# A masked four-block Flamingo kernel: the last attention in one pass with a ScalarE copy for its maxima, masks built in setup, attention prologues loaded head by head

## The chip, the cores and the metric

The kernel runs on one core of one Trainium2 chip. The metric is device time in microseconds (us) of one execution. The kernel before has a median of 5430.07 us over three runs (5429.27 to 5433.93).

## The reference, cut to what matters

The model has 2048 tokens of 256 features, and a context of 1601 positions that serves as keys and values. Four blocks follow each other, each a cross attention and a feed-forward part, both added through a `tanh` gate:

```python
for L in (0, 1, 2, 3):
    x = x + tanh(g_xattn[L]) * xattn_L(layernorm(x), ctx)
    x = x + tanh(g_ffn[L])   * ffn_L(layernorm(x))
```

Attention 0 has 16 heads of 16 and two additive masks of -1e9: a causal one, and one on padded context positions (`v_mask`). Attention 1 has 8 heads of 32, attention 2 has 16 heads of 64. Attention 3 has 16 heads of 16, and takes its softmax over the heads of one pair of query and key, so every (query, key) pair needs a maximum and a sum over 16 scores. Its result goes through the output weights `Wo`.

## The kernel before, in words

**Phases.** The program is a row of phases. Each (`phase`, L63) is one block in which the five engines run their own instruction streams, joined by semaphores; at its end all engines meet and SyncE clears the semaphores.

**Start.** `setup` (L103) loads `x`, the context and the gates, and builds constants. Then `xattn_l0` normalises and projects to queries, keys and values, which go to scratch tensors in HBM as bf16 parts. After it `mask_tables` (L795) is a phase of its own: it loads the 1601 mask words as a row and as columns, and VectorE makes three bf16 parts of the padding row by a chain of dependent steps; GpSimd makes the causal tables.

**Attentions 0 to 2** share `attention` (L864). Four heads are a group. For each block of 512 queries the kernel first needs the maxima over the keys of 16 units (4 heads by 4 tiles of 128 queries), each in 4 chunks of keys: TensorE makes scores, VectorE reduces them (L1001, L1019, L1022). In the main loop these maxima are made for the next block beside the present one. Only for the first block a prologue phase (L1050 to L1103) does it alone. There SyncE loads the keys and queries of all four heads, one DMA for each product of parts; VectorE sets three rows of `k_st` to one (L1098), and with masks six rows of `q_st` (L1100), which has to be over before the query loads are issued; TensorE starts when all of it has landed.

**Attention 3** is `attention_over_heads` (L2269). Queries are taken in tiles of 128, keys in 13 tiles of 128 (the last has 65 rows). A unit is one query tile by one key tile with all 16 heads: 2048 score columns in two halves of 8 heads. A half fills two of PSUM's banks, and three such slots are used in turn, so of three units in a row the halves lie side by side in two (`together(u)`) and apart in one. A loop makes two passes of `Q_TILES = 8` query tiles, 104 units each; each pass is a phase, with two query loads at its start and stores of the last tile at its end.

The engines work on a unit `u` so:

- TensorE: 16 score matmuls (L2363), of which half `g` waits for the exponential of half `g - 3`; the maximum is subtracted by an accumulated matmul (L2374); and with a lag of three units the values (L2386).
- VectorE, in this order: the maximum of unit `u + 2`, then the normalisation of unit `u`, a reciprocal (L2450) and a multiplication (L2454). Side by side halves take one reduction (L2433). Halves that lie apart take two reductions, each as soon as its half is there, and a small one over the two results:

```python
for half in range(2):
    dve.wait_ge(s_psum, 2 * u + half + 1)
    dve.tensor_reduce(m_half[0:kw, half, :], half_unit(u, half).rearrange("p h q -> p q h"), AX.X, ALU.max)
...
dve.tensor_reduce(m, m_half[0:kw].rearrange("p a q -> p q a"), AX.X, ALU.max)
```

- ScalarE: two exponentials (L2418), one for each half. GpSimd: the sum over heads in four steps (L2471, L2475).

**Output of attention 3.** `out_l3` (L2485) loads `Wo` in a phase of its own (`load`, L291) and then multiplies (`linear`, L301).

Of the kernel before, what the change touches and what calls it, by code (L numbers as in the profile page):

```python
# [12 lines left out]
F32 = mybir.dt.float32  # L13
BF16 = mybir.dt.bfloat16
# [88 lines left out]
def setup(nc, C, A):  # L103

    with phase(nc, "loaded", "built", "cleared") as (block, loaded, built, cleared):
        @block.sync
        def _(sp):
            sp.dma_start(C.xT[:, :, :], A["xT"].rearrange("(c p) t -> p c t", p=P)).then_inc(loaded, 16)
            sp.dma_start(C.ctxT[:, :, 0:S], A["ctxT"].rearrange("(c p) t -> p c t", p=P)).then_inc(loaded, 16)
            sp.dma_start(C.gates[:, 0:4], A["g_xattn"].partition_broadcast(P)).then_inc(loaded, 16)  # L110
            sp.dma_start(C.gates[:, 4:8], A["g_ffn"].partition_broadcast(P)).then_inc(loaded, 16)
            sp.wait_ge(loaded, 64)

        @block.scalar
        def _(act):
            act.wait_ge(loaded, 64)
            act.activation(C.gates[:, :], C.gates[:, :], ACT.Tanh)

        @block.vector
        def _(dve):  # L120
            dve.memset(C.ctxT[:, :, S:T], 0.0)
            dve.memset(C.mean_w[:, :], 1.0 / D)
            dve.memset(C.ones32[:, :], 1.0)
            dve.memset(C.eps[:, :], LN_EPS)

        @block.gpsimd
        def _(pool):
            pool.memset(C.ident[:, :], 1.0).then_inc(cleared, 1)
            pool.memset(C.identb[:, :], 1.0).then_inc(cleared, 1)
            pool.memset(C.identh[:, :], 1.0).then_inc(cleared, 1)  # L130
            pool.memset(C.pick_block[:, :, :], 0.0).then_inc(cleared, 1)
            pool.wait_ge(cleared, 4)
            for m in (C.ident, C.identb, C.identh):
                pool.affine_select(out=m[:, :], in_=m[:, :], compare_op=ALU.is_equal, fill=0.0, base=0,
                                   pattern=[[-1, P]], channel_multiplier=1).then_inc(built, 1)

            pool.affine_select(out=C.pick_block[:, :, :], in_=C.pick_block[:, :, :], compare_op=ALU.not_equal,
                               fill=1.0, base=0, pattern=[[-32, TB], [0, P]], channel_multiplier=1).then_inc(built, 1)
# [652 lines left out]
class Masks:  # L791
    pass


def mask_tables(nc, C, A, held):  # L795


    M = Masks()

    def sb(name, shape, dt=F32):  # L800
        return tile(nc, held, name, shape, dt)

    M.pad_parts = sb("pad_parts", [P, 3, S], BF16)
    M.no_maxima = sb("no_maxima", [P, HG, TW], BF16)
    M.pad_col, M.pad_col2 = sb("pad_col", [P, KT]), sb("pad_col2", [P, KT])
    M.above = sb("above", [P, 3 * P + TW])
    M.below = sb("below", [P, P], BF16)
    M.neg_ident = sb("neg_ident", [P, 3, P], BF16)
    with ExitStack() as inner:
        row_i = tile(nc, inner, "row_i", [1, S], I32)  # L810
        pad_row, pad_left = tile(nc, inner, "pad_row", [1, S]), tile(nc, inner, "pad_left", [1, S])
        col_i = tile(nc, inner, "col_i", [P, KT], I32)
        with phase(nc, "ints_in", "step", "built") as (block, ints_in, step, built):
            mask = A["mask"]

            @block.sync
            def _(sp):
                sp.dma_start(row_i[:, :], mask.rearrange("(a s) -> a s", a=1)).then_inc(ints_in, 16)
                sp.wait_ge(step, 1)
                with nc.allow_non_contiguous_dma("1601 mask words, once"):  # L820
                    sp.dma_start(col_i[:, 0:KT - 1], mask[0:(KT - 1) * P].rearrange("(k p) -> p k", p=P)).then_inc(ints_in, 16)
                    sp.dma_start(col_i[0:KLAST, KT - 1:KT], mask[(KT - 1) * P:S].rearrange("(p k) -> p k", k=1)).then_inc(ints_in, 16)

            @block.vector
            def _(dve):
                dve.memset(col_i[:, :], 0).then_inc(step, 1)
                dve.wait_ge(ints_in, 48)
                dve.tensor_copy(pad_row[:, :], row_i[:, :]).then_inc(step, 1)
                dve.tensor_copy(M.pad_col[:, :], col_i[:, :]).then_inc(step, 1)
                dve.wait_ge(step, 3)  # L830

                dve.tensor_scalar(pad_row[:, :], pad_row[:, :], 1.0, NEG, ALU.subtract, ALU.mult).then_inc(step, 1)
                dve.tensor_scalar(M.pad_col[:, :], M.pad_col[:, :], 1.0, NEG, ALU.subtract, ALU.mult).then_inc(step, 1)
                dve.wait_ge(step, 5)
                dve.memset(M.no_maxima[:, :, :], 0.0)
                dve.tensor_copy(M.pad_parts[0:1, 0, :], pad_row[:, :]).then_inc(step, 1)
                dve.wait_ge(step, 6)
                dve.tensor_tensor(pad_left[:, :], pad_row[:, :], M.pad_parts[0:1, 0, :], ALU.subtract).then_inc(step, 1)
                dve.wait_ge(step, 7)
                dve.tensor_copy(M.pad_parts[0:1, 1, :], pad_left[:, :]).then_inc(step, 1)  # L840
                dve.wait_ge(step, 8)
                dve.tensor_tensor(M.pad_parts[0:1, 2, :], pad_left[:, :], M.pad_parts[0:1, 1, :], ALU.subtract)
                dve.tensor_scalar(M.pad_col2[:, :], M.pad_col[:, :], NEG, None, ALU.subtract)
                for n in range(3):
                    dve.tensor_scalar(M.neg_ident[:, n, :], C.identb[:, :], -NEG_PARTS[n], None, ALU.mult)

            @block.gpsimd
            def _(pool):
                pool.memset(M.above[:, :], 1.0).then_inc(built, 1)
                pool.memset(M.below[:, :], 1.0).then_inc(built, 1)  # L850
                pool.wait_ge(built, 2)

                pool.affine_select(out=M.above[:, :], in_=M.above[:, :], compare_op=ALU.is_gt, fill=0.0,
                                   base=-3 * P, pattern=[[1, 3 * P + TW]], channel_multiplier=-1).then_inc(built, 1)

                pool.wait_ge(built, 3)
                pool.tensor_scalar(M.above[:, :], M.above[:, :], -NEG, 0.0, ALU.mult, ALU.add)

                pool.affine_select(out=M.below[:, :], in_=M.below[:, :], compare_op=ALU.is_gt, fill=0.0,
                                   base=0, pattern=[[-1, P]], channel_multiplier=1).then_inc(built, 1)  # L860
    return M


def attention(nc, C, name, heads, dh, split, q_scr, k_scr, v_scr, m_scr, out, columns, masks=None,  # L864
# [80 lines left out]
    with ExitStack() as held:  # L945
# [104 lines left out]
        with phase(nc, "k_in", "q_in", "later_in", "m_out", "m_in", "smax_ready", "smax_done", "m_step", "mT_ready", "mrow_ready",  # L1050
                   "later_done", "cleared", "ones_set") as (
                block, k_in, q_in, later_in, m_out, m_in, smax_ready, smax_done, m_step, mT_ready, mrow_ready,
                later_done, cleared, ones_set):
# [1553 lines left out]
```

## Time and profile before

| | |
|---|---|
| median of three runs | 5430.07 us |
| profiled execution, its own time | 5429.43 us |
| its span, first to last instruction | 5427.7 us |
| mean granted TensorE clock | 0.886 of full speed |
| busy, share of the span | TensorE 81%, VectorE 67%, ScalarE 41%, GpSimd 32% |

The shares are averages over stages with different limits. A stage is read from the list of instructions in order of time: a line has the start, the time that the merged instructions take, engine, source line, operation, output and inputs, how many instructions are merged, and in brackets how long the engine had been idle and what ended that. The view by stretches has for each the busy time and, in brackets, the instructions of TensorE, its weight loads, VectorE, ScalarE and GpSimd, then the granted clock, the busy share of the DMA engines and GB/s.

### The profile page before, as it was taken

The page shows a single profiled execution, that of the slowest core. Times are in us where ns is not written, and L with a number is a line of the kernel's source. Part 1 is how long each engine was busy: PE and PEld are TensorE (multiplying, and loading weights), DVE is VectorE, ACT ScalarE, POOL GpSimd, SP SyncE. Part 2 cuts the span into 40 slices and gives each one's busy share as a digit, 9 for nine tenths or more (in the row PEclk, how much of TensorE's full clock was granted, in tenths as well). Part 3 has the DMA queues.
Part 4 walks back from the last instruction along what each step waited for, and adds up shares of the span by engine and source line. Part 5 has one row for each costly group of instructions (what it writes and reads, how often), then busy time and mean ns, then how long its engine had stood idle before and what let it go on. Part 6 is the DMA issues. An engine that isn't in the chain of part 4 may idle for free. (4 is left out here: it accounts for less than half of the span.)

```text
span 5427.7 us, 70923 instructions
## 1 busy us (share of the span) xinstructions
PE 4416.8 (81%) x26366; PEld 1862.8 (34%) x26378; DVE 3640.4 (67%) x5205; ACT 2201.7 (41%) x3349; POOL 1735.9 (32%) x1087
## 2 busy tenths in 40 slices
PE   5897997627899887797999899977996777677775
PEld 2232332313222235442222222234443444344443
DVE  6787787574777221246777677742227999799995
ACT  1676775202466422343555455521113333233331
POOL 0000000020000000003666566620005888688882
PEclk7899998869799898898999999988997877687777
DMA  4111010001200002233020202035001000000000
GB/s 127 27 29 20 19 31 26 0 0 57 43 16 8 22 4 93 92 142 83 20 51 20 51 21 51 20 130 78 23 2 33 9 6 9 9 8 6 9 6 21
DMA packets 198910, 193.57 MB, mean 36 GB/s; under 512 B 66603, under 2 KB 170475, under 8 KB 197944
## 3 DMA queue, kind: packets, MB, share of 16 engines
q1 hardware_dynamic: 194424, 180.86, 13.0%
q10 hardware_dynamic: 4160, 8.39, 0.4%
q8 instruction: 201, 3.29, 0.3%
q14 instruction: 125, 1.02, 0.1%
HBM read 122.71 MB, written 59.89 MB: 34 GB/s over the span
## 5 line engine op out<-in xcount | busy, mean ns | idle before, releaser
L1340 ACT ACTIVATE a2e_st<-ps,fp_cols 128x512 f32<-128x512 f32 (+1 forms) x832 | 534.0, 685 | 466.8 <-PE ps L1207 466.4
L2418 ACT ACTIVATE e_heads<-ps 128x1024 f32<-128x1024 f32 (+1 forms) x416 | 403.0, 1020 | 778.7 <-PE ps L2374 778.7
L1019 DVE TENSOR_REDUCE a2mx_part<-ps 128x1 f32<-128x512 f32 x1088 | 586.5, 569 | 186.6 <-PE ps L1001 185.7
L1136 POOL TENSOR_TENSOR a2acc<-a2acc,a2e_st 128x1536 f32<-128x1536 f32 (+1 forms) x176 | 619.8, 3521 | 263.0 <-ACT a2e_st L1340 260.7
L2471 POOL TENSOR_TENSOR sum_a<-e_heads 128x1024 f32<-128x1024 f32 (+1 forms) x208 | 489.1, 2351 | 545.4 <-ACT e_heads L2418 544.7
L2475 POOL TENSOR_TENSOR sum_a<-sum_a 128x512 f32<-128x512 f32 (+5 forms) x624 | 509.8, 817 | 48.9
L1207 PE MATMUL ps<-a2q_st,a2k_st 128*128 128x512 f16 (+3 forms) x1664 | 484.0, 383 | 14.3 <-issue 9.4
L1019 DVE TENSOR_REDUCE a0mx_part<-ps 128x1 f32<-128x512 f32 (+1 forms) x816 | 424.4, 565 | 102.3 <-PE ps L1001 98.6
L2454 DVE TENSOR_TENSOR e_heads<-e_heads,ps 128x2048 f32<-128x2048 f32 (+1 forms) x208 | 475.6, 2286 | 7.2
L2363 PE MATMUL ps<-q_heads,k_heads 96*128 96x128 bf16 (+1 forms) x3328 | 313.6, 254 | 195.9 <-ACT e_heads L2418 164.5
L1232 PE MATMUL ps<-a2e_st,a2v_st 128*64 128x512 f32 (+1 forms) x1664 | 448.8, 618 | 0.0
L1001 PE MATMUL ps<-a0k_st,a0q_st 102*128 102x512 bf16 x1088 | 355.7, 353 | 76.4 <-DMA a0q_st<-no_maxima 43.0
L2374 PE MATMUL ps<-max_top,neg_identb 128*128 128x512 bf16 (+1 forms) x832 | 296.0, 493 | 142.5 <-DVE max_top L2444 91.4
L1001 PE MATMUL ps<-a2k_st,a2q_st 128*128 128x512 f16 x1088 | 370.4, 346 | 34.1 <-DMA a2q_st<-scr_q 27.2
L2363 PEld LDWEIGHTS ps<-q_heads,k_heads 96*128 96x128 bf16 (+1 forms) x3328 | 237.8, 115 | 359.4 <-ACT e_heads L2418 312.3
L2433 DVE TENSOR_REDUCE max_top<-ps 128x128 bf16<-128x2048 f32 (+1 forms) x138 | 315.9, 2289 | 47.8 <-PE ps L2363 45.4
L1019 DVE TENSOR_REDUCE a1mx_part<-ps 128x1 f32<-128x512 f32 (+1 forms) x512 | 268.5, 569 | 96.0 <-PE ps L1001 90.9
L1207 PE MATMUL ps<-a0q_st,a0k_st 99*128 99x512 bf16 (+1 forms) x832 | 307.6, 390 | 26.1 <-issue 14.3
L416 POOL PARTITION_ALL_REDUCE fp_all<-fp_max x12 | 4.1, 388 | 1002.5 <-DVE fp_max L392 1002.5
L1340 ACT ACTIVATE a1e_st<-ps,fp_cols 128x512 f32<-128x512 f32 (+1 forms) x416 | 261.1, 686 | 129.6 <-PE ps L1207 128.8
L2386 PE MATMUL ps<-e_heads,v_heads 128*32 128x128 f32 x6656 | 294.7, 333 | 8.3 <-DVE e_heads L2454 8.3
L1342 ACT ACTIVATE a0e_st<-ps,pad_col 128x512 f32<-128x512 f32 x384 | 241.2, 687 | 102.0 <-PE ps L1207 101.1
(378 smaller groups left out, 6629.7 us busy)
## 6 DMA issues: line engine op xcount, KB each, us to landing
w<-in_L_ffn_w SPq DMA_DIRECT2D x16, 1024.0 KB, 7.4
a2q_st<-scr_q SPq DMA_DIRECT2D x54, 256.0 KB, 4.8
a2k_st<-scr_k SPq DMA_DIRECT2D x15, 800.5 KB, 11.2
a2v_st<-scr_v SPq DMA_DIRECT2D x5, 1664.0 KB, 18.8
scr_k<-k_part SPq DMA_DIRECT2D x32, 256.0 KB, 2.4
scr_q<-q_part SPq DMA_DIRECT2D x32, 256.0 KB, 2.4
scr_o<-a2on SPq DMA_DIRECT2D x32, 256.0 KB, 2.1
attended<-scr_o ACTq DMA_DIRECT2D x4, 2048.0 KB, 20.6
```

The lines of the kernel that those rows point to most:

```text
L1001: pe.matmul(C.ps[:, SMAX + count % SMAX_N, 0:chunk_cols(c)], q_st[0:max_rows, s % Q_SLOTS, 0, j, d * P:(d + 1) * P], k_st[0:max_rows, s // ...
L1019: last = dve.tensor_reduce(to, src, AX.X, ALU.max)
L1136: eng.tensor_tensor(a, first, e_st[0:kw, t % E_SLOTS, heads_, :], ALU.add).then_inc(mine, 1)
L1207: last = pe.matmul(to, k_st[0:r, s // TB, ch, j, ks], q_st[0:r, s % Q_SLOTS, ch, j, :], start=ch == 0, stop=ch == m_chunk)
L1232: last = pe.matmul(C.ps[64 * (j % 2):64 * (j % 2) + 64, PV + n, :], v[:, j, :], e[:, j, :], **flags)
L1340: last = act.activation(to, src, ACT.Exp, scale=exp_scale[0:kw, :])
L2363: last = pe.matmul(to[:, i, :], k_st[0:R, h, kt * P:kt * P + kw], q_st[0:R, n % 2, h, :], start=i % HG == 0, stop=True, skip_group_check=True)
L2418: act.activation(e_st[0:kw, u % E_SLOTS, HP * half:HP * half + HP, :], half_unit(u, half), ACT.Exp).then_inc(exp_done, 1)
L2433: dve.tensor_reduce(m, all_heads(u), AX.XY, ALU.max).then_inc(max_done, 1)
L2454: dve.tensor_tensor(e, e, r, ALU.mult).then_inc(p_done, 1)
L2471: pool.tensor_tensor(a, e[:, 0:8, :], e[:, 8:16, :], ALU.add).then_inc(sum_step, 1)
L2475: pool.tensor_tensor(a[:, 0:n, :], a[:, 0:n, :], a[:, n:2 * n, :], ALU.add).then_inc(sum_step, 1)
```

## The change

Five edits:

1. The masks are made in `setup`. Its loads are put in another order (gates, the mask row, `x`, the mask columns, the context), the vector chain of `mask_tables` runs there, and the phase `mask_tables` goes. A new table `with_padding` holds ones.
2. The prologues of attentions 0 to 2 load by head: for each head one DMA for each product of keys and of queries, and with masks three rows of padding, one DMA of zeros and one of ones. Each head has a semaphore, for which TensorE waits before the head's first unit. The fill of six rows of `q_st` goes; TensorE now waits for the fill of `k_st`. In attention 2 the second chunk of parts is loaded afterwards, as is what the other buffers need.
3. The last attention takes all 16 query tiles in one pass (208 units).
4. For a unit whose halves lie apart, ScalarE copies the first half to SBUF as bf16; VectorE takes the larger of that and the second half for each element, and reduces the 8 results.
5. `Wo` is loaded in the last attention, after the first two query loads; the phase for it goes.

```diff
@@ attention_over_heads
-Q_TILES = 8
+Q_TILES = 16
...
+                for to, from_ in later:
+                    sp.dma_start(to, from_).then_inc(later_in, 16)
...
+                def copy_half(u):
+                    kw = rows_of(u)
+                    act.wait_ge(s_psum, 2 * u + 1)
+                    act.activation(first_half[0:kw], half_unit(u, 0), ACT.Copy).then_inc(copied, 1)
+
+                if not together(1):
+                    copy_half(1)
                 for u in range(UNITS):
...
                         act.activation(e_st[0:kw, u % E_SLOTS, HP * half:HP * half + HP, :], half_unit(u, half),
                                        ACT.Exp).then_inc(exp_done, 1)
+                    if u + 2 < UNITS and not together(u + 2):
+                        copy_half(u + 2)
...
-                    for half in range(2):
-                        dve.wait_ge(s_psum, 2 * u + half + 1)
-                        dve.tensor_reduce(m_half[0:kw, half, :], half_unit(u, half).rearrange("p h q -> p q h"), AX.X,
-                                          ALU.max).then_inc(half_max, 1)
...
+                    dve.wait_ge(s_psum, 2 * (u + 1))
+                    dve.wait_ge(copied, apart_before(u) + 1)
+                    dve.tensor_tensor(m_pairs[0:kw], half_unit(u, 1), first_half[0:kw], ALU.max).then_inc(pairs_max, 1)
...
-                    dve.tensor_reduce(m, m_half[0:kw].rearrange("p a q -> p q a"), AX.X, ALU.max).then_inc(max_done, 1)
+                    dve.wait_ge(pairs_max, apart_before(u) + 1)
+                    dve.tensor_reduce(m, m_pairs[0:kw].rearrange("p h q -> p q h"), AX.X, ALU.max).then_inc(max_done, 1)
@@ attention, the prologue
-                load_k(sp, 0, 0, k_in)
...
-                    sp.wait_ge(ones_set, 2)
-                load_q(sp, 0, 0, q_in)
...
+                for j in range(HG):
+                    load_head(sp, k_st[:, 0], k_scr, 1, j, slice(0, S), head_in[j], 0)
+                    load_head(sp, q_st[:, 0], q_scr, 0, j, first, head_in[j], 0)
+                    if masks is not None:
                         for part in range(3):
+                            sp.dma_start(k_st[pad_at + part:pad_at + part + 1, 0, m_chunk, j, :],
+                                         masks.pad_parts[0:1, part, :]).then_inc(head_in[j], 16)
+                        sp.dma_start(q_st[m_row:pad_at, 0, m_chunk, j], masks.no_maxima[0:3, j, :]).then_inc(head_in[j], 16)
+                        sp.dma_start(q_st[pad_at:pad_at + 3, 0, m_chunk, j], masks.with_padding[0:3, j, :]).then_inc(head_in[j], 16)
...
             def _(pe):
+                pe.wait_ge(units_set, 1)
                 for u in range(UNITS):
+                    if u % TB == 0:
+                        pe.wait_ge(head_in[u // TB], 16 * head_loads)
...
             def _(dve):
-                dve.memset(k_st[m_row:m_row + 3, 0, m_chunk, :, :], split.unit).then_inc(ones_set, 1)
-                if masks is not None:
-                    dve.memset(q_st[m_row:pad_at + 3, :, m_chunk, :, :], 1.0).then_inc(ones_set, 1)
+                dve.memset(k_st[m_row:m_row + 3, 0, m_chunk, :, :], split.unit).then_inc(units_set, 1)
@@ setup, its order on SyncE
+                sp.dma_start(C.gates[:, 0:4], A["g_xattn"].partition_broadcast(P)).then_inc(gates_in, 16)
+                sp.dma_start(C.gates[:, 4:8], A["g_ffn"].partition_broadcast(P)).then_inc(gates_in, 16)
+                sp.dma_start(row_i[:, :], mask.rearrange("(a s) -> a s", a=1)).then_inc(ints_in, 16)
+                sp.dma_start(C.xT[:, :, :], A["xT"].rearrange("(c p) t -> p c t", p=P)).then_inc(loaded, 16)
+                sp.wait_ge(step, 1)
...
+                    sp.dma_start(col_i[:, 0:KT - 1], mask[0:(KT - 1) * P].rearrange("(k p) -> p k", p=P)).then_inc(ints_in, 16)
...
+                sp.dma_start(C.ctxT[:, :, 0:S], A["ctxT"].rearrange("(c p) t -> p c t", p=P)).then_inc(loaded, 16)
...
+                dve.wait_ge(ints_in, 48)
```

## Rows read from the trace of the kernel before

**Rows 1.** Busy time by engine in one stretch of the last attention, first pass.

```profile
4320.00:4520.00 200.00, 149.99 (x1826) 89.49 (x1826) 195.81 (x130) 70.50 (x75) 168.09 (x141) 0.79 0.04 9
```

**Rows 2.** Timeline of the last attention: a unit after an apart one, then one apart.

```profile
5104.47 2.29 DVE L2433 TENSOR_REDUCE max_top<-ps 128x128 bf16<-128x2048 f32 x1 [0.18 <-PE ps L2363]
...
5114.12 0.62 PE L2363 MATMUL ps<-q_heads,k_heads 96*128 96x128 bf16 x8 [0.74 <-ACT e_heads L2418]
...
5115.38 2.34 DVE L2438 TENSOR_REDUCE max_half<-ps 128x128 bf16<-128x1024 f32 x2
...
5117.76 0.42 DVE L2444 TENSOR_REDUCE max_top<-max_half 128x128 bf16<-128x256 bf16 x1
5118.10 0.95 DVE L2450 RECIPROCAL ps<-sum_a 128x128 f32<-128x128 f32 x1
```

**Rows 3.** Groups of instructions by line: count, busy us and mean ns, idle before.

```profile
L2418 ACT ACTIVATE e_heads<-ps 128x1024 f32<-128x1024 f32 (+1 forms) x416 | 403.0, 1020 | 778.7 <-PE ps L2374 778.7
...
L200 DVE TENSOR_TENSOR hT<-xT,ps 128x1024 f32<-128x1024 f32 x24 | 28.6, 1193 | 27.3 <-PE ps L171 27.3
```

**Rows 4.** Timeline, VectorE from the end of the first pass into the second.

```profile
4713.46 0.96 DVE L2450 RECIPROCAL ps<-sum_a 65x128 f32<-65x128 f32 x1 [1.92 <-POOL sum_a L2475]
...
4737.29 2.29 DVE L2433 TENSOR_REDUCE max_top<-ps 128x128 bf16<-128x2048 f32 x1 [20.56 <-PE ps L2363]
...
4742.86 1.23 DVE L2438 TENSOR_REDUCE max_half<-ps 128x128 bf16<-128x1024 f32 x1 [2.15 <-PE ps L2363]
...
4747.82 2.29 DVE L2433 TENSOR_REDUCE max_top<-ps 128x128 bf16<-128x2048 f32 x1 [3.28 <-PE ps L2363]
```

**Rows 5.** Timeline behind the last attention: the load of the output weights, then TensorE.

```profile
5345.88 0.41 SPq L297 DMA_DIRECT2D w_o<-in_L_xattn_Wo  x1
5349.86 0.50 PEld L312 LDWEIGHTS ps<-hT,w_o 128*128 128x128 f32 x2 [13.78 <-issue]
```

**Rows 6.** DMA issues of the first 160 us: count, KB each, us to landing.

```profile
xT<-in_xT SPq DMA_DIRECT2D x1, 2048.0 KB, 7.9
```

**Rows 7.** Timeline of the start.

```profile
13.34 0.21 ACT L117 ACTIVATE gates<-gates 128x8 f32<-128x8 f32 x1 [11.25 <-DMA gates<-in_g_ffn]
...
14.26 9.32 PE L673 MATMUL ps<-xT,mean_w 128*128 128x512 f32 x16 [14.26 <-PEq L69]
```

**Rows 8.** Timeline of the mask phase.

```profile
84.80 0.33 SPq L818 DMA_DIRECT2D row_i<-in_mask  x1
...
88.18 0.98 DVE L828 CAST pad_row<-row_i 1x1601 f32<-1x1601 int32 x1 [3.24 <-DMA col_i<-in_mask]
...
97.09 0.38 DVE L845 TENSOR_SCALAR neg_ident<-identb 128x128 bf16<-128x128 bf16 x3
```

**Rows 9.** Timeline of the prologue of attention 0.

```profile
98.12 2.69 SPq L972 DMA_DIRECT2D a0k_st<-scr_k  x6
...
99.53 5.39 DVE L1098 MEMSET a0k_st<- 3x6404 bf16 x1 [2.06 <-issue]
100.85 3.84 SPq L1076 DMA_DIRECT2D a0k_st<-pad_parts  x6
...
113.49 2.67 SPq L972 DMA_DIRECT2D a0q_st<-scr_q  x6
...
118.51 30.48 PE L1001 MATMUL ps<-a0k_st,a0q_st 102*128 102x512 bf16 x64 [42.99 <-DMA a0q_st<-no_maxima]
```

**Rows 10.** Timeline of the prologues of attentions 1 and 2.

```profile
1359.76 5.39 DVE L1098 MEMSET a1k_st<- 3x6404 f16 x1 [6.21 <-issue]
...
1368.75 1.61 PE L1001 MATMUL ps<-a1k_st,a1q_st 96*128 96x512 f16 x4 [17.42 <-DMA a1q_st<-scr_qh]
...
2440.59 5.39 DVE L1098 MEMSET a2k_st<- 3x6404 f16 x1 [6.43 <-issue]
2441.32 8.28 SPq L972 DMA_DIRECT2D a2q_st<-scr_q  x6
...
2459.11 1.60 PE L1001 MATMUL ps<-a2k_st,a2q_st 128*128 128x512 f16 x4 [27.16 <-DMA a2q_st<-scr_q]
```

More of the change, by code:

```diff
@@ L100, in bank @@
         return self.ps[:, b, :]
[L103 to L138, printed above, removed]
@@ new lines, with __init__, sb @@
+class Masks:
+    def __init__(self, nc, held):
+        def sb(name, shape, dt=F32):
+            return tile(nc, held, name, shape, dt)
+        self.pad_parts = sb("pad_parts", [P, 3, S], BF16)
+        self.no_maxima = sb("no_maxima", [P, HG, TW], BF16)
+        self.with_padding = sb("with_padding", [P, HG, TW], BF16)
+        self.pad_col, self.pad_col2 = sb("pad_col", [P, KT]), sb("pad_col2", [P, KT])
+        self.above = sb("above", [P, 3 * P + TW])
+        self.below = sb("below", [P, P], BF16)
+        self.neg_ident = sb("neg_ident", [P, 3, P], BF16)
@@ L788, in _ @@
                 Q.take_out_block(act, C, q_sems, TB - 1)
[L791 to L861, printed above, removed]
@@ L1047, in cut_maxima @@
             dve.tensor_copy(m_rows[:, :], mT).then_inc(mrow_ready, 1)
[L1050 to L1053, printed above, removed]
+        with phase(nc, "head_in0", "head_in1", "head_in2", "head_in3", "later_in", "m_out", "m_in", "smax_ready", "smax_done",
+                   "m_step", "mT_ready", "mrow_ready", "later_done", "cleared", "units_set") as (
+                block, head_in0, head_in1, head_in2, head_in3, later_in, m_out, m_in, smax_ready, smax_done,
+                m_step, mT_ready, mrow_ready, later_done, cleared, units_set):
+            head_in = (head_in0, head_in1, head_in2, head_in3)
+            first = slice(0, TW)
             @block.gpsimd
@@ L1081, in _ @@
+                for ch in range(1, len(chunks)):
+                    for j in range(HG):
+                        load_head(sp, k_st[:, 0], k_scr, 1, j, slice(0, S), later_in, ch)
+                        load_head(sp, q_st[:, 0], q_scr, 0, j, first, later_in, ch)
+                        later += 2 * len(chunks[ch])
                 load_q(sp, 1, 0, later_in)
                 load_v(sp, 0, 0, later_in)
+                later += q_loads + 1
+                if masks is not None:
+                    for part in range(3):
+                        sp.dma_start(k_st[pad_at + part:pad_at + part + 1, 1, m_chunk, :, :],
+                                     masks.pad_parts[0:1, part:part + 1, :].to_broadcast([1, HG, S])).then_inc(later_in, 16)
+                    for slot in range(1, Q_SLOTS):
+                        sp.dma_start(q_st[pad_at:pad_at + 3, slot, m_chunk], masks.with_padding[0:3]).then_inc(later_in, 16)
+                    later += 3 + Q_SLOTS - 1
@@ L1448, in xattn_l0 @@
     heads, dh = 16, 16
-    with ExitStack() as held:
-        w = tile(nc, held, "w_qkv", [P, 3, DC, D])
-        normalise_and_project(
-            nc, C, C.xT, SPLIT3, (w[:, 0], dh ** -0.5, None, W["q256"]), (w[:, 1], 1.0, None, W["k256"]),
-            (w[:, 2], heads, dh, 32, None, W["v0"]),
-            loads=[(w[:, n], features(A["L0_xattn_" + k])) for n, k in enumerate(("Wq", "Wk", "Wv"))])
-    with ExitStack() as held:
-        masks = mask_tables(nc, C, A, held)
+    with ExitStack() as kept:
+        masks = Masks(nc, kept)
+        setup(nc, C, A, masks)
+        with ExitStack() as held:
+            w = tile(nc, held, "w_qkv", [P, 3, DC, D])
+            normalise_and_project(
+                nc, C, C.xT, SPLIT3, (w[:, 0], dh ** -0.5, None, W["q256"]), (w[:, 1], 1.0, None, W["k256"]),
+                (w[:, 2], heads, dh, 32, None, W["v0"]),
+                loads=[(w[:, n], features(A["L0_xattn_" + k])) for n, k in enumerate(("Wq", "Wk", "Wv"))])
         attention(nc, C, "a0", heads, dh, SPLIT3, W["q256"], W["k256"], W["v0"], W["m"], C.hT, 32, masks)
@@ L2263, in _, with attention_over_heads @@
                                                  op0=ALU.mult, op1=ALU.add).then_inc(out_done, 1)
-Q_TILES = 8
-def attention_over_heads(nc, C, q_scr, heads_kv, out):
+Q_TILES = 16
+def attention_over_heads(nc, C, q_scr, heads_kv, out, later):
     heads, dh = 16, 16
@@ L2314, in together, with apart_before @@
                 return slot_of(u, 0) < slot_of(u, 1)
+            def apart_before(u):
+                return sum(not together(x) for x in range(u))
             def all_heads(u):
```

120 lines of the change are left out of this document (90 added, 30 removed).

## The prediction

> **What bounds the kernel now.** I read the busy time by stretches first. In the last attention VectorE is busy 195.81 of 200 us, GpSimd 168.09, ScalarE 70.50 [rows 1]: here what VectorE does is the time, and anything that ScalarE takes over from it is a gain. The reader is to see that the idle rest is 4.19 us over some 35 units. The timeline inside a unit [rows 2] then shows which of its steps an edit touches, and whether the data that a step needs are there when VectorE comes to it. The other four edits touch edges between stages, where no engine is the limit and a wait for loads or for a fill sets the start; there I read in the timeline which instruction starts last and what it waited for [rows 4, 5, 7 to 10].
>
> **The change part by part.**
>
> *Units whose halves lie apart.* Before, VectorE spends 2.72 us on such a maximum, from 5115.38 to 5118.10 [rows 2]: two reductions of 1024 elements in 2.34, a gap of 0.04, the small one of 0.42, and 0.08 of that is overlapped by the next instruction. Now it runs an elementwise maximum with one operand in PSUM and 1024 results, for which the nearest row has 1.19 [rows 3], the gap of 0.04, and one reduction of 1024 elements, of which each of the two had 1.21; less the overlap that is 1.19 + 0.04 + 1.21 - 0.08 = 2.36, so 0.36 less. Of 208 units 69 are apart in one pass (u = 1, 4, ... 205): 69 x 0.36 = 25, and I take 24. The reduction's operand is now 16 bit in SBUF, which no row of this size shows. At the rate of the small reduction, which has such an operand (0.42 for 256 elements), it would be 1.68 and the unit 2.83, 0.11 more than before: 8 lost. At half its price it would be 0.6, and 66 are gained. I stay with 1.21, since the 16 bit row shows no faster rate.
>
> The copy costs ScalarE 69 x 1.02 [rows 3]. It waits for scores that follow the exponentials of the unit two before, and what is queued behind it is the next unit's first exponential. That waited 778.7 / 208 = 3.74 us on average anyway [rows 3], against some 1 us of scores and 1.02 of copy; GpSimd and TensorE, who wait for the exponential, see nothing. It is hidden; uncovered it would be 69 x 1.02 = 70. GpSimd stays second: a unit that is 2% shorter brings its 168.09 of 200 to 86%. VectorE has a new wait: it now needs the second half before it begins. In the row those scores end at 5114.12 + 0.62 = 5114.74 and VectorE comes at 5115.38 [rows 2], so 0.64 are in hand there. Behind an apart unit, where the same chain was longer, VectorE came 0.18 early [rows 2]. I count nothing for it, and carry it as a rival.
>
> *One pass.* From the first pass into the second VectorE is idle 1.92 + 20.56 + 2.15 + 3.28 = 27.91 us [rows 4]: the last sum is awaited, the last tile is stored, queries are loaded, and the first units find no other work. In one pass the queries of tile 8 are loaded two tiles ahead, and these units wait as others do, some 0.12 each [rows 1], 0.4 in all. At the very start unit 1 loses the early reduction of its first half, 0.7. So -27, between -28 and -24.
>
> *Output weights.* Their phase stands between 5345.88 and TensorE's start at 5349.86 [rows 5]. Both of its ends are phase boundaries, of which one goes with it: -4.0. The 256 KB are now loaded under 1200 us of other work; they are queued ahead of nothing but the queries of tile 2, needed two tiles later.
>
> *Masks in setup.* The phase goes: from 84.80 to 98.12 [rows 8, 9], -13.3. Setup grows. It ended with the gates, which came last, at 13.34 + 0.21 [rows 7]. Now VectorE's mask chain ends it. Its columns are queued behind `x`, which took 7.9 us to land [rows 6]; issued as the fourth load at about 2.3, that is 10.2, and I put the columns at 11.5. The chain takes 88.18 to 97.09 + 0.38, 9.3 us [rows 8], with one fill in it that now goes ahead. So 20.8 instead of 13.55, 7.3 more: -6.0 net. If the columns don't wait for `x`, they land 3.4 after their issue (84.80 to 88.18 [rows 8]), the chain ends near 14.4 and the net is -12.5; if they also wait for the context, to 13.3, the net is -4.2.
>
> *Prologue of attention 0.* TensorE starts at 118.51 and its 64 matmuls take 30.48 at VectorE's pace, 7.6 a head, to 148.99 [rows 9]. Its start waits for two fills and then the query loads. Now the first fill alone counts (99.53 + 5.39 = 104.9), and each head needs 17 DMAs, 68 in all, on SyncE. Product loads were issued at 2.69 / 6 = 0.45 and padding rows at 3.84 / 6 = 0.64; the last query load was issued by 116.16 and all had landed 2.35 later [rows 9]. A head's DMAs have a quarter of the rows; I take 0.42 and 0.58: 12 x 0.42 + 5 x 0.58 = 7.9 a head. The fourth head is there at 98.12 + 4 x 7.9 + 2.35 = 132.1 and done at 139.7: -9. At 0.33 each (the mask row [rows 8]) the first head is there at 106.1, VectorE's pace counts and it is -12.5; at 0.64 each the fourth comes at 144 and it is +2.6. Behind these are the loads for later; the turned maxima, queued after them, need them out only at the end.
>
> The Trainium skill ("DMA: Bandwidth & Descriptors", sections "Anatomy of one DMA" and "Bandwidth") speaks against this edit: it gives each DMA a fixed cost of about 2.0 us and wants them batched to 1 MiB. Taken one after another, 68 would be 136 us by that page and the edit a loss of some 95 us. The trace does not agree for DMAs on one queue: six were issued in 2.69 us [rows 9], and the fixed cost shows once, in the 2.35 us behind the last.
>
> *Attentions 1 and 2.* The phases begin 1.41 before the fill (98.12 and 99.53 in attention 0 [rows 9]), at 1358.35 and 2439.18. TensorE did not wait for this fill, now it does: it ends at 1365.15 and 2445.98 [rows 10]. Head 0 needs 6 and 4 DMAs: at 0.45 and 2.35 to land, 1363.4 and 2443.3. So the fill ends last and TensorE starts 0.1 behind it: 1368.75 - 1365.25 = 3.5, and 2459.11 - 2446.1 = 13.0. At 1.38 a DMA, as six took behind 2.4 MB of keys (8.28 [rows 10]), it is 1369 and 2447: 0 and -12. I take -3.5 and -12.9.
>
> **The sum:** -24 - 27 - 4.0 - 6.0 - 9 - 3.5 - 12.9 = -86.4. The profiled execution took 5429.43 (span 5427.7), 0.64 below the median, so 5343.0 for it and 5343.7 for a median: I say 5343.
>
> **The rivals.**
>
> *A, the chain decides in apart units.* The old form reduced the first half while the second was on its way; after the second came it needed 1.21 + 0.04 + 0.42 - 0.08 = 1.59, the new form needs 2.36. If the chain from maximum to exponential to scores is late there, up to 0.77 x 69 = 53 us come back. For it: VectorE came early behind apart units [rows 2], and with less work it comes earlier everywhere. Against it: 0.64 in hand ahead of one, idle of 2% [rows 1]. With 0.5 us in each of 69, 35: 5378.
>
> *B, SyncE sets the prologues' pace:* 0.64 for each DMA in attention 0 (+2.6 for -9), and 1.38 in attentions 1 and 2 (0 and -12). That gives back 11.6 + 3.5 + 0.9 = 16: 5359.
>
> *C, the 16 bit reduction is fast:* 66 for 24, 5301. Against it is the small reduction's rate [rows 2].
>
> *D, slower than before: small DMAs wait for each other on SyncE's queue.* At x us a DMA the prologue of attention 0 ends 68x + 10 behind its start instead of 50.9, attention 1's 24x + 10 instead of some 42, attention 2 stays at -12. With the other -61 this is slower by 0.2% from x = 1.7. At 2.35, the time to land [rows 9], it is +119 + 24 - 12 - 61 = +70: 5500. For it: 1.38 was reached behind large loads [rows 10]; against it, 0.45 and 0.64 in the stage itself [rows 9]. The fixed cost in the Trainium skill ("DMA: Bandwidth & Descriptors", section "Anatomy of one DMA") would be this case.
>
> *E, the one pass does not save its 27* because TensorE, which has waits of its own there, or VectorE's order keeps the gap elsewhere, or two shortfalls come together: 5370 or more.
>
> **How the numbers follow.** Forecast 0.72, A 0.10, B 0.08, C 0.03, D 0.04, E 0.03. The forecast's own range, from the bounds of setup (-12.5 to -4.2), of the first prologue and of the apart units, is 5326 to 5362. The range 5322 to 5368 takes in B and leaves out A, C, D and part of E, just under 2 in 10. About 0.2% (11 us) is what a measurement of this kernel tells from no change. Only D is slower, 0.04; of E 0.02 may be within it; faster 0.94.
>
> **What would show it.** VectorE's elementwise maximum near 1.19 and the reduction near 1.21, x69; no idle of over 5 us between units; VectorE's idle ahead of apart units under 0.2. The prologues' first matmuls 11, 7 and 7 us behind their phase's start; TensorE's first matmul of the projection near 21.5 instead of 14.26. Wrong would be: DMA issues over 0.64 in the prologues, an idle of VectorE of 0.5 at each apart unit, ScalarE's exponentials waiting for the copy, or the mask columns landing after the context.

## The result, and the profile after

The changed kernel takes 5394.39 us (5392.1 to 5395.37, 4 runs), the kernel before 5430.41 beside it (4 runs as well): a ratio of 0.9933, interval 0.9921 to 0.9945. It is faster, as forecast, but by 36 us and not by 86; 5343 and the range 5322 to 5368 are missed. The profiled execution took 5393.45 (span 5391.7).

I read the groups of instructions by line first, since the forecast gave their durations. These are VectorE's and ScalarE's of the last attention (count, busy us and mean ns, idle before):

```profile
L2461 DVE TENSOR_REDUCE max_top<-ps 128x128 bf16<-128x2048 f32 (+1 forms) x139 | 317.6, 2285 | 15.1 <-PE ps L2384 14.2
L2470 DVE TENSOR_REDUCE max_top<-max_pairs 128x128 bf16<-128x1024 bf16 (+1 forms) x69 | 131.1, 1900 | 7.4 <-DVE max_pairs L2466 0.5
L2466 DVE TENSOR_TENSOR max_pairs<-ps,first_half 128x1024 bf16<-128x1024 f32 (+1 forms) x69 | 84.0, 1218 | 12.7 <-PE ps L2384 12.6
...
L2434 ACT ACTIVATE first_half<-ps 128x1024 bf16<-128x1024 f32 (+1 forms) x69 | 70.6, 1023 | 58.7 <-PE ps L2384 58.7
```

The elementwise maximum (L2466) is where it was put, 1.22. The reduction behind it (L2470) takes 1.90 instead of 1.21. In the timeline an apart maximum now lasts from 5084.96 to 5088.09, 3.13 us, where the three reductions of before lasted 2.72 [rows 2]:

```profile
5084.96 1.22 DVE L2466 TENSOR_TENSOR max_pairs<-ps,first_half 128x1024 bf16<-128x1024 f32 x1
...
5086.28 1.89 DVE L2470 TENSOR_REDUCE max_top<-max_pairs 128x128 bf16<-128x1024 bf16 x1
...
5088.09 0.95 DVE L2476 RECIPROCAL ps<-sum_a 128x128 f32<-128x128 f32 x1
```

VectorE still bounds the stage. The busy times of the same stretch as [rows 1] (PE, PEld, DVE, ACT, POOL, then granted clock, DMA share, GB/s) have it at 195.29 of 200:

```profile
4320.00:4520.00 200.00, 134.68 (x1783) 83.98 (x1780) 195.29 (x117) 80.32 (x84) 165.80 (x140) 0.86 0.03 7
```

For the edges I read the timeline. Setup, with the second column load's issue, the start of the mask chain and TensorE's first matmul:

```profile
3.06 4.88 SPq L138 DMA_DIRECT2D col_i<-in_mask  x1
...
11.79 0.98 DVE L157 CAST pad_row<-row_i 1x1601 f32<-1x1601 int32 x1 [6.49 <-DMA col_i<-in_mask]
...
21.02 1.19 PE L734 MATMUL ps<-xT,mean_w 128*128 128x512 f32 x1 [21.02 <-PEq L69]
```

The prologue of attention 0: the loads of its first head, the first matmuls of heads 0 and 1, and the fourth head's:

```profile
91.38 2.67 SPq L966 DMA_DIRECT2D a0k_st<-scr_k  x6
...
94.10 2.73 SPq L966 DMA_DIRECT2D a0q_st<-scr_q  x6
96.88 1.93 SPq L1074 DMA_DIRECT2D a0k_st<-pad_parts  x3
98.84 0.73 SPq L1076 DMA_DIRECT2D a0q_st<-no_maxima  x1
99.62 0.66 SPq L1077 DMA_DIRECT2D a0q_st<-with_padding  x1
100.32 2.73 SPq L966 DMA_DIRECT2D a0k_st<-scr_k  x6
...
101.47 7.22 PE L995 MATMUL ps<-a0k_st,a0q_st 102*128 102x512 bf16 x16 [19.24 <-DMA a0q_st<-with_padding]
...
110.25 2.07 PE L995 MATMUL ps<-a0k_st,a0q_st 102*128 102x512 bf16 x5 [1.55 <-DMA a0q_st<-with_padding]
...
128.00 7.15 PE L995 MATMUL ps<-a0k_st,a0q_st 102*128 102x512 bf16 x16 [1.75 <-DMA a0q_st<-with_padding]
```

The prologues of attentions 1 and 2, fill and first matmul:

```profile
1345.59 5.39 DVE L1112 MEMSET a1k_st<- 3x6404 f16 x1 [6.72 <-issue]
...
1351.04 1.63 PE L995 MATMUL ps<-a1k_st,a1q_st 96*128 96x512 f16 x4 [14.38 <-DVE a1k_st L1112]
...
2422.70 5.39 DVE L1112 MEMSET a2k_st<- 3x6404 f16 x1 [6.94 <-issue]
...
2428.16 1.63 PE L995 MATMUL ps<-a2k_st,a2q_st 128*128 128x512 f16 x4 [14.61 <-DVE a2k_st L1112]
```

And the ends of the last attention, with TensorE's start on the output weights. First the kernel after:

```profile
4090.92 2.29 DVE L2461 TENSOR_REDUCE max_top<-ps 128x128 bf16<-128x2048 f32 x1 [7.96 <-PE ps L2384]
...
5298.95 2.28 DVE L2480 TENSOR_TENSOR e_heads<-e_heads,ps 65x2048 f32<-65x2048 f32 x1
...
5303.29 0.60 ACT L2429 ACTIVATE o_heads<-ps 128x512 f32<-128x512 f32 x1 [10.48 <-PE ps L2407]
...
5312.64 12.68 PE L373 MATMUL ps<-hT,w_o_last 128*128 x22 [9.42 <-DVEq L378]
```

The same three rows of the kernel before (its TensorE start is in [rows 5]):

```profile
4120.57 2.29 DVE L2433 TENSOR_REDUCE max_top<-ps 128x128 bf16<-128x2048 f32 x1 [8.90 <-PE ps L2363]
...
5332.26 2.28 DVE L2454 TENSOR_TENSOR e_heads<-e_heads,ps 65x2048 f32<-65x2048 f32 x1
...
5336.60 0.60 ACT L2408 ACTIVATE o_heads<-ps 128x512 f32<-128x512 f32 x1 [10.47 <-PE ps L2386]
```

Each stage measured from its own start, before and after:

| stage, from where to where | before | after | change | forecast |
|---|---|---|---|---|
| start of the program to the first load of attention 0 | 98.12 | 91.38 | -6.7 | -6.0 |
| attention 0, that load to the end of the prologue's matmuls | 50.87 | 43.77 | -7.1 | -9 |
| attention 1, fill to first matmul | 8.99 | 5.45 | -3.5 | -3.5 |
| attention 2, fill to first matmul | 18.52 | 5.46 | -13.1 | -12.9 |
| last attention, first maximum to the end of the last multiplication | 1213.97 | 1210.31 | -3.7 | -51 |
| last output copy to TensorE on the output weights | 13.26 | 9.35 | -3.9 | -4.0 |

They sum to -38.0, the spans differ by 36.0; the other 2 lie in the stages between and were not broken down. The miss is one row: the last attention gave 3.7 of 51.

### The profile page after: what moved, and what is told of

Same layout as the page of the kernel before. It is cut to its first block and busy times, and to the rows that moved or that the text cites. A ratio compares the mean times of both kernels' runs of the same rounds, so it can differ in the third digit from the quotient of the medians.

```text
span 5391.7 us, 70743 instructions
## 1 busy us (share of the span) xinstructions
PE 4371.7 (81%) x26366; PEld 1851.5 (34%) x26378; DVE 3653.6 (68%) x5134; ACT 2269.0 (42%) x3417; POOL 1736.9 (32%) x1087
## 5 line engine op out<-in xcount | busy, mean ns | idle before, releaser
L2501 POOL TENSOR_TENSOR sum_a<-sum_a 128x512 f32<-128x512 f32 (+5 forms) x624 | 508.8, 815 | 48.9
L2395 PE MATMUL ps<-max_top,neg_identb 128*128 128x512 bf16 (+1 forms) x832 | 251.9, 432 | 185.0 <-DVE max_top L2470 126.5
L2461 DVE TENSOR_REDUCE max_top<-ps 128x128 bf16<-128x2048 f32 (+1 forms) x139 | 317.6, 2285 | 15.1 <-PE ps L2384 14.2
```

What stands on the lines that cost most here:

```text
L2461: dve.tensor_reduce(m, all_heads(u), AX.XY, ALU.max).then_inc(max_done, 1)
L2501: pool.tensor_tensor(a[:, 0:n, :], a[:, 0:n, :], a[:, n:2 * n, :], ALU.add).then_inc(sum_step, 1)
```

## The experiments

My theory was that the reduction of `max_pairs` is the whole miss: (1.90 - 1.21) x 69 = 48. That left open whether the one pass had given its 27, and why the reduction is slow: the 16 bit numbers (width), the 256 bytes from one read to the next (gap), or GpSimd's sums at the same time (contention).

**e1, the old maximum in one pass.**

```diff
-if u + 2 < UNITS and not together(u + 2):
-    copy_half(u + 2)
...
-dve.tensor_tensor(m_pairs[0:kw], half_unit(u, 1), first_half[0:kw], ALU.max).then_inc(pairs_max, 1)
...
-dve.tensor_reduce(m, m_pairs[0:kw].rearrange("p h q -> p q h"), AX.X, ALU.max).then_inc(max_done, 1)
+for half in range(2):
...
+    dve.tensor_reduce(m_half[0:kw, half, :], half_unit(u, half).rearrange("p h q -> p q h"), AX.X, ALU.max)...
...
+dve.tensor_reduce(m, m_half[0:kw].rearrange("p a q -> p q a"), AX.X, ALU.max).then_inc(max_done, 1)
```

> The changed kernel with the maximum of an apart unit as it was before: two half reductions out of PSUM (1.21 each) and the small one (0.42), no copy by ScalarE; one pass, the output weights, setup and prologues stay changed. Theory (the reduction of max_pairs is the whole miss): an apart maximum costs 2.72 instead of 3.13 us, 69 of them give 0.41 x 69 = 28, so 5394.4 - 28 = 5366. Rival (the copies also took stalls of VectorE away, whose idle time ahead of the together maxima fell from 47.8 to 15.1 us with the change): these come back, up to some 20 us, and the time is 5375 to 5386. A time of 5394 or more would say that the two ways cost the same and that the miss lies in the one pass.

5372.0, ratio 0.9893 (0.9877 to 0.991): 22 less than the whole change. So the new maximum is a loss by itself, and the change is better without it. It is 22 and not the 28 of one unit's rows times 69, since the form of e1 is not quite that of before. Its unit lasts 2.79 us and not 2.72 [rows 2], with 0.10 idle ahead of the small reduction where [rows 2] has 0.04, and (3.13 - 2.79) x 69 = 23:

```profile
5103.51 2.35 DVE L2461 TENSOR_REDUCE max_half<-ps 128x128 bf16<-128x1024 f32 x2
5105.96 0.42 DVE L2466 TENSOR_REDUCE max_top<-max_half 128x128 bf16<-128x256 bf16 x1
5106.30 0.95 DVE L2472 RECIPROCAL ps<-sum_a 128x128 f32<-128x128 f32 x1
```

The stalls that the rival named came back in part and nearly cancel out: VectorE's idle ahead of the together maxima is 23.0 us for 15.1 with the change, but ahead of the apart ones 2.2 for 12.7.

**e6, one pass undone** on top of e1 (`Q_TILES` 16 to 8).

> The kernel of e1 (5372.0) with the last attention in two passes of eight token tiles, as before the change, so that one pass alone is undone. Theory (the one pass saves the emptying and filling between the passes, 27 us by the rows of before): 5399, with the output weights loaded twice beside the work at no price. Rival (the one pass saves nothing, because the VectorE that bounds the stage makes the time up elsewhere): 5372 to 5380, and then the 36 us that the change saved would have to come from the setup and the prologues alone.

5400.2, ratio 0.9944 (0.9925 to 0.9963): 28 more than e1. The one pass gives what the idle rows of [rows 4] said, 27. In the two traces the stage from the first maximum to the last multiplication takes 1188.1 in e1 and 1214.7 in e6, 26.6 apart. With the kernel before at 1213.97 and the changed one at 1210.31, the -3.7 divides into -26.6 by the pass and +22.2 by the maximum, with 0.7 by which e6 differs from the kernel before.

**e2, 32 bit pairs.**

```diff
-m_pairs = tile(nc, held, "max_pairs", [P, HP, QW], BF16)
+m_pairs = tile(nc, held, "max_pairs", [P, HP, QW])
```

> The changed kernel with max_pairs held as 32 bit numbers; the tile's order (head by head, 128 tokens each) is the same, so the reduction still jumps from head to head, now 512 bytes. Width theory (a reduction is slow where it reads 16 bit numbers out of SBUF): the reduction falls from 1.90 to about 1.2 us, 0.69 x 69 = 48, and the time is about 5347. Gap theory (it is slow where successive reads out of SBUF lie a head apart): it stays at 1.90 or grows, 5394 or more. Contention theory (it is slow because GpSimd's sums use SBUF at the same time): 1.90, 5394.

5396.4, ratio 0.9938 (0.9921 to 0.9954), the time of the changed kernel. The group by line shows the reduction as slow as on 16 bits, so width is out:

```profile
L2470 DVE TENSOR_REDUCE max_top<-max_pairs 128x128 bf16<-128x1024 f32 x64 | 122.4, 1912 | 6.9 <-DVE max_pairs L2466 0.5
L2466 DVE TENSOR_TENSOR max_pairs<-ps,first_half 128x1024 f32<-128x1024 f32 x64 | 77.9, 1217 | 12.7 <-PE ps L2384 12.4
```

**e3, pairs by token.**

```diff
-dve.tensor_tensor(m_pairs[0:kw], half_unit(u, 1), first_half[0:kw], ALU.max)
+dve.tensor_tensor(m_pairs[0:kw].rearrange("p q h -> p h q"), half_unit(u, 1), first_half[0:kw], ALU.max)
-dve.tensor_reduce(m, m_pairs[0:kw].rearrange("p h q -> p q h"), AX.X, ALU.max)
+dve.tensor_reduce(m, m_pairs[0:kw], AX.X, ALU.max)
```

> The changed kernel with max_pairs laid out token by token, so that the two-operand maximum writes 16 bytes apart and the reduction reads eight 16 bit numbers that lie side by side. Width theory: the reduction stays at 1.90 us, 5394 if the scattered writes cost nothing. Gap theory: the reduction falls to about 1.2 us, 5347, more by what the scattered writes cost the two-operand maximum (1.22 us now; if they cost it as much as the reads cost the reduction, 1.9, and the gain is gone: 5394). Contention theory: 1.90.

5616.4, ratio 1.0344 (1.0327 to 1.0361). The total is bad and the answer clear, by line again:

```profile
L2466 DVE TENSOR_TENSOR max_pairs<-ps,first_half 128x1024 bf16<-128x1024 f32 x64 | 305.3, 4771 | 13.0 <-PE ps L2384 12.8
...
L2470 DVE TENSOR_REDUCE max_top<-max_pairs 128x128 bf16<-128x1024 bf16 x64 | 78.1, 1220 | 6.9 <-DVE max_pairs L2466 0.5
```

Side by side, the same 1024 16 bit numbers out of SBUF take 1.22, the time of 1024 out of PSUM, with GpSimd at work as before. So the gap is it. The price went to the writer: 4.77 instead of 1.22 for writes 16 bytes apart, far above the 1.9 that I had allowed for.

**e10, GpSimd's sums cut to one head,** in the changed kernel.

```diff
-pool.tensor_tensor(a, e[:, 0:8, :], e[:, 8:16, :], ALU.add).then_inc(sum_step, 1)
+pool.tensor_tensor(a[:, 0:1, :], e[:, 0:1, :], e[:, 8:9, :], ALU.add).then_inc(sum_step, 1)
...
```

> The changed kernel with GpSimd's four sums of a unit cut to one head each, so that the sums of the softmax are left out in the main; the apart maximum is as changed. Gap theory, as e2 and e3 left it (successive reads of a reduction out of SBUF that lie a head apart are slow by themselves): the reduction of max_pairs stays at 1.90 us. Contention theory (GpSimd's use of SBUF slows it, as it slows the two-operand steps of e4): it falls below 1.9, to 1.2 at best. The time is within some 5 us of 5394 under the first, up to 48 less under the second.

5399.0, from one execution. The reduction stays, so contention is out for it:

```profile
L2470 DVE TENSOR_REDUCE max_top<-max_pairs 128x128 bf16<-128x1024 bf16 (+1 forms) x69 | 129.5, 1877 | 7.4 <-DVE max_pairs L2466 0.5
```

The Trainium skill ("Advanced Engine Details and Errata", section "SBUF Cachelines") says that accesses to SBUF which go to another 16 byte line each time pay a penalty. The runs agree in direction: 1.90 and 1.91 at 256 and 512 bytes, 1.22 side by side. Out of PSUM a 512 byte gap shows nothing of the kind: 2.34 for two reductions of 1024 [rows 2].

**e4, a tree of two-operand maxima** in place of the reduction, each over whole heads side by side.

```diff
-dve.tensor_reduce(m, m_pairs[0:kw].rearrange("p h q -> p q h"), AX.X, ALU.max).then_inc(max_done, 1)
+for n in (4, 2):
+    dve.wait_ge(pairs_max, ...)
+    dve.tensor_tensor(m_pairs[0:kw, 0:n], m_pairs[0:kw, 0:n], m_pairs[0:kw, n:2 * n], ALU.max).then_inc(pairs_max, 1)
+dve.tensor_tensor(m, m_pairs[0:kw, 0], m_pairs[0:kw, 1], ALU.max).then_inc(max_done, 1)
```

> The changed kernel with the reduction of max_pairs replaced by three two-operand maxima over whole heads (512, 256 and 128 numbers of 16 bits, read and written side by side), each waiting for the one before. At the rate of the two-operand maximum out of PSUM (1.22 us for 1024) they take 0.62 + 0.33 + 0.19 = 1.14 and three hand-overs of about 0.04, 1.26 us in place of 1.94: 0.68 x 69 = 47, 5347. Width theory (16 bit reads are slow on VectorE in any operation): 0.95 + 0.48 + 0.24 + 0.12 = 1.8, 5385. If 16 bit numbers side by side go twice as fast as 32 bit ones: about 0.35 + 0.2 + 0.13 + 0.12 = 0.8, 1.14 x 69 = 79, 5316.

5496.1, ratio 1.0125 (1.0108 to 1.0142): slower than before the change, against all three of my expectations. The steps by line:

```profile
L2469 DVE TENSOR_TENSOR max_pairs<-max_pairs 128x256 bf16<-128x256 bf16 x64 | 78.9, 1233 | 2.2
...
L2469 DVE TENSOR_TENSOR max_pairs<-max_pairs 128x512 bf16<-128x512 bf16 x64 | 77.1, 1205 | 2.2
L2474 DVE TENSOR_TENSOR max_top<-max_pairs 128x128 bf16<-128x128 bf16 x64 | 40.4, 631 | 6.6
```

Half the numbers take as long, so these are not rates but waits. The timeline of one unit shows for what:

```profile
5112.59 2.36 POOL L2501 TENSOR_TENSOR sum_a<-e_heads 128x1024 f32<-128x1024 f32 x1
5114.06 1.17 DVE L2469 TENSOR_TENSOR max_pairs<-max_pairs 128x512 bf16<-128x512 bf16 x1
...
5115.02 1.32 POOL L2505 TENSOR_TENSOR sum_a<-sum_a 128x512 f32<-128x512 f32 x1
5115.26 1.23 DVE L2469 TENSOR_TENSOR max_pairs<-max_pairs 128x256 bf16<-128x256 bf16 x1
```

Each step begins while a GpSimd sum runs and ends shortly behind that sum: 0.28 us for 512 numbers, 0.15 for 256. So it is in all 69 apart units of this trace, and for the step of 128 numbers with 0.08.

**e7, the same tree with GpSimd's sums cut** as in e10.

> The kernel of e4 (the tree of two-operand maxima, 5496) with GpSimd's four sums of a unit cut to one head each (128 numbers), so that the sums of the softmax are left out in the main. Contention theory (a VectorE operation with both operands in SBUF waits while GpSimd works): the steps of 512, 256 and 128 numbers, 1.21, 1.23 and 0.63 us in e4, fall to at most 0.6, 0.35 and 0.2, since GpSimd is idle most of the time. Rate theory (such an operation on 16 bit numbers has that duration by itself): they stay. The reduction's slow reads are not in this kernel.

5341.9 from one execution, not comparable in time as the sums are missing. The steps fall to 0.55, 0.32 and 0.23 on average, and those that find no GpSimd sum running take 0.42, 0.29 and 0.23:

```profile
L2469 DVE TENSOR_TENSOR max_pairs<-max_pairs 128x512 bf16<-128x512 bf16 x64 | 35.0, 547 | 2.2
...
L2469 DVE TENSOR_TENSOR max_pairs<-max_pairs 128x256 bf16<-128x256 bf16 x64 | 20.4, 319 | 2.2
...
L2474 DVE TENSOR_TENSOR max_top<-max_pairs 128x128 bf16<-128x128 bf16 x64 | 14.7, 230 | 6.6
```

So contention is real where both operands lie in SBUF, and absent for the reduction, which has one. The Trainium skill ("SBUF — State Buffer", section "SBUF: two separate sides") says that a VectorE operation with two SBUF inputs and a GpSimd operation that reads SBUF lock each other out. For VectorE the traces agree, by the ends of its steps in e4. GpSimd lost little: its three later sums of a unit took 513.5 us in all in e4, for 508.8 in the changed kernel.

**e5, no apart maximum at all.** A reduction out of PSUM can read the slots 2 and 0 with a step over slot 1.

```diff
 at = slot_of(u, 0)
-return pairs[0:rows_of(u), at:at + 2, :].rearrange("p s (h q) -> p q s h", q=QW)
+both = slice(at, at + 2) if together(u) else slice(0, 3, 2)
+return pairs[0:rows_of(u), both, :].rearrange("p s (h q) -> p q s h", q=QW)
...
-for g in (2 * u + SLOTS, 2 * u + SLOTS + 1):
+for g in (2 * u + 2, 2 * u + SLOTS, 2 * u + SLOTS + 1):
+    if g == 2 * u + 2 and together(u) or g == 2 * u + 4 and not together(u + 1):
+        continue
...
 dve.wait_ge(s_psum, 2 * (u + 1))
+if not together(u):
+    dve.wait_ge(exp_done, 2 * u)
```

> The kernel of e1 (5372.0) with no apart maximum at all: a unit whose halves lie in the slots 2 and 0 is read by one reduction that steps over slot 1, as the other units are by one over neighbouring slots. So that nothing else touches slot 1 meanwhile, the next unit's first half is scored after this unit's maximum is subtracted, and the reduction waits until ScalarE has taken the exponents out of slot 1. Theory (VectorE bounds the stage, and a reduction out of PSUM has the same rate over a step as over neighbours): 2.29 instead of 2.72 us, 0.43 x 69 = 30 less, 5342; the scores that moved fall into the time in which TensorE waits for ScalarE (1.17 us in a period), so they cost nothing. Rival (the moved scores and the wait come into the way: TensorE's 0.6 to 0.95 us ahead of the next maximum in 69 units, up to 65): 5372 to 5405. Second rival (a reduction over a step is slow in PSUM too, as the one out of SBUF is): 2048 numbers at 1.85 ns, 3.8 us, 1.1 x 69 = 75 more, 5447.

5339.4, ratio 0.9834 (0.9818 to 0.985): 91 less than before, 55 less than the change, 33 less than e1 where 30 were expected. All 208 maxima are one instruction at one duration, and of the idle before them 1.0 us in all is for the exponentials that the new wait names. That 30 came so near is partly luck. It set 2.72, which leaves out the 0.08 that overlaps the next instruction, against 2.29, which has it in; against the 2.79 of e1 a unit saves 2.79 - 2.21 = 0.58, 40 in all. And the rival came true in part: without the first wait of the stage, the idle ahead of all maxima is 27 us for 17 in e1. In the traces the stage takes 1155.2 for 1188.1. The maxima by line:

```profile
L2459 DVE TENSOR_REDUCE max_top<-ps 128x128 bf16<-128x2048 f32 (+1 forms) x208 | 475.4, 2285 | 35.4 <-PE ps L2383 33.9 <-ACT e_heads L2445 1.0
```

**e8, the small rows of attention 0's prologue on ScalarE's queue,** in the changed kernel.

```diff
+@block.scalar
+def _(act):
+    for j in range(HG):
...
-        sp.dma_start(q_st[m_row:pad_at, 0, m_chunk, j], masks.no_maxima[0:3, j, :]).then_inc(head_in[j], 16)
+        act.dma_start(q_st[m_row:pad_at, 0, m_chunk, j], masks.no_maxima[0:3, j, :]).then_inc(head_in[j], 16)
...
```

> The changed kernel (5394.4) with the five small transfers per head of attention 0's prologue (pad_parts, no_maxima, with_padding) issued by ScalarE, which is idle there, and the twelve of k and q by SyncE as they are. Theory (SyncE's issue sets the pace of the prologue: 17 transfers take it 8.86 us for a head, of which 3.3 are these five, while the scores and maxima of a head take 7.2): the first head's scores start some 3 us earlier, at the end of VectorE's memset, and the three waits of 1.55 to 1.75 us at the other heads go, together 8 us: 5386. Rival (the transfers and not their issue set the pace, or ScalarE's queue is as late): 5394.

5389.5, ratio 0.9931 (0.9914 to 0.9948), not told from the changed kernel by the total. The stage shows it: from the first load to the end of the fourth head's matmuls it is 39.45 instead of 43.77, 4.3 less and not 8.

```profile
92.17 3.26 SPq L966 DMA_DIRECT2D a0k_st<-scr_k  x6
...
95.48 4.04 SPq L966 DMA_DIRECT2D a0q_st<-scr_q  x6
...
101.15 7.22 PE L995 MATMUL ps<-a0k_st,a0q_st 102*128 102x512 bf16 x16 [18.06 <-DMA a0q_st<-scr_q]
108.63 7.49 PE L995 MATMUL ps<-a0k_st,a0q_st 102*128 102x512 bf16 x16 [0.26 <-DMA a0q_st<-scr_q]
...
124.09 7.53 PE L995 MATMUL ps<-a0k_st,a0q_st 102*128 102x512 bf16 x16 [0.22 <-DVE a0mx_part L1016]
```

The later heads wait 0.2 to 0.3 us and not 1.55 to 1.75. The first head gained 1.1 and not 3: its matmuls still wait for `scr_q`, and SyncE's twelve issues took 7.3 us beside ScalarE's instead of 5.4. For the third head, when ScalarE had issued its last, they took 5.5 again.

**e9, e5 and e8 together.**

> The kernel of e5 (5339.4, every maximum by one reduction) with the edit of e8 (the five small transfers of a head issued by ScalarE, 5389.5 where the changed kernel had 5394.4). The two lie in different stages, so if both are what they were taken for the gains add up: 5339.4 - 4.9 = 5334 to 5335. If e8's difference was no more than the spread of the runs: 5339.

5342.2, ratio 0.9833 (0.982 to 0.9846): the same as e5. The 4 us of the prologue are there in its trace, and the stages behind it, whose code is that of e5, ran 7 us longer in the profiled execution, the longest of five: from the last maximum of attention 0 to the first scores of the last attention 880.3 to 4093.0, against 886.4 to 4092.0 in e5. So the forecast 5334 to 5335 was not met, and the total can't settle a gain of 4.

## Why the prediction was wrong

Step by step:

- **Apart units: the step that failed.** The prediction said of the reduction, "I stay with 1.21, since the 16 bit row shows no faster rate." It measured 1.90. That row ruled out a gain and said nothing against a loss: it is the small reduction, the one row with a 16 bit operand in SBUF that lies 256 bytes from read to read, and its rate gave 1.68, which I had worked out and kept as the bound of "8 lost". I took the price of the row with the same count of numbers but another memory. Even the bound fell short. By differences, the 768 numbers from 256 to 1024 cost 1.48 us, 1.93 ns each, where the 1024 from 1024 to 2048 out of PSUM cost 1.08, 1.05 ns each. Why eight numbers to a result cost more each than two was not tried. So 3.13 and not 2.36 for the unit, of which 0.69 is the reduction, 0.03 the elementwise maximum and the rest the gap between them (0.10 for 0.04); the term is +22 by e1 instead of -24, 46 of the 50 missed. The range fails at the same step: it claims the bounds of the apart units, but with "8 lost" for 24 gained the sum is 5375, above 5368, and no rival had a slower reduction.
- **One pass:** -27 forecast, 28 by e6 against e1. Right, and by the idle that was named. Rival E has the right times (5370 or more), but its first reason, a pass that saves nothing, is out, and the miss is one shortfall and not two.
- **ScalarE's copy:** hidden at most units, but not at every one. Rival A, whose mark was an idle of 0.5 us at each apart unit, is out: 12.6 of the 12.7 us ahead of the elementwise maximum fall on 6 units of 69, the first and five others. At these five the prediction had the order wrong. What is queued behind the copy there is not an exponential but ScalarE's copy of the finished output (`o_heads`), for which TensorE's products with the values wait:

```profile
4490.34 1.02 ACT L2434 ACTIVATE first_half<-ps 128x1024 bf16<-128x1024 f32 x1 [1.13 <-PE ps L2384]
4491.26 0.59 ACT L2429 ACTIVATE o_heads<-ps 128x512 f32<-128x512 f32 x1
...
4491.99 1.93 PE L2407 MATMUL ps<-e_heads,v_heads 128*32 128x128 f32 x32 [1.69 <-ACT o_heads L2429]
...
4496.73 1.23 DVE L2466 TENSOR_TENSOR max_pairs<-ps,first_half 128x1024 bf16<-128x1024 f32 x1 [1.82 <-PE ps L2384]
```

  TensorE waits 8.5 us at the five, VectorE 1.8 to 2.0 at each, 9.3 in all; e1, which has no copy of halves, has neither wait, so they are part of the +22. No run moved the copy behind the output; what that would give back is open.
- **Output weights, attentions 1 and 2:** -3.9, -3.5 and -13.1 for -4.0, -3.5 and -12.9. The fill ends last in both, as said.
- **Masks in setup:** -6.7 for -6.0. The columns came behind `x`, which was issued at 2.10 and took 9.0 to land: the issue of their second load took 4.88 us, they released VectorE at 11.79 for 11.5, and TensorE began at 21.02 for 21.5. In the mask phase, with no `x` ahead, the last had come 3.4 behind the first issue [rows 8].
- **Prologue of attention 0:** -7.1 for -9. I had let the issues shrink with the rows, to 0.42 and 0.58; they stayed at 0.45 and 0.66, about those of [rows 9], so a head takes SyncE 8.86 us and not 7.9, and heads 1 to 3 wait 1.55 to 1.75 each. This is rival B in part. Rival D (transfers one after another) is out: 17 issues in 8.86.

## What to carry to other kernels

Price an instruction whose operand moves by a row with the same memory and the same distance from read to read, before the count of numbers; where such a row gives a loss, "no faster" is no reason to set it aside. Before a step is split and part of it given to another engine, ask whether one access pattern can cover the whole: a reduction that steps over a slot (e5) was worth 55 us more than the copy, the elementwise maximum and the reduction. Next to a GpSimd that is busy in SBUF keep one operand of VectorE's elementwise work in PSUM: such a maximum of 1024 took 1.22 in the changed kernel and in e10. Before a step is given to an engine that looks idle, look through all that this engine does in the stage for what will queue behind it.

## What the runs showed of the hardware

- A reduction of 1024 numbers out of SBUF takes 1.90 us with 256 bytes from read to read and 1.91 with 512, but 1.22 side by side; out of PSUM 1.21 with 512 bytes.
- A reduction of 2048 numbers over two PSUM slots with a third between them takes as long as over neighbours: 2.285 us on average over the 208 of e5, and over the 139 of the changed kernel.
- 1024 writes of 16 bits into SBUF that lie 16 bytes apart take an elementwise VectorE operation from 1.22 to 4.77 us. Why it is so much more than the reads wasn't tried.
- VectorE steps with both operands in SBUF took 1.21, 1.23 and 0.63 us beside a busy GpSimd, and 0.55, 0.32 and 0.23 beside one with little to do. In e4 each ended 0.28, 0.15 and 0.08 us behind the GpSimd sum that ran when it began.
- Twelve DMAs issued by SyncE took 5.4 us alone and 7.3 while ScalarE issued its own.
